# Edge ranges, squares, kernel sums and gates in another order in the first part of a two-layer graph kernel

**Trace summary.** The page is one execution under the profiler, slowest core; times in us unless marked ns, Lnnn a source line. Parts: engine busy times, 40 slices in busy tenths (PEclk is TensorE's granted clock), DMA queues, the critical chain, the costliest instruction groups (busy, mean ns, idle before and its releaser), DMA issues.

```text
span 863.0 us, 10928 instructions
## 1 busy us (share of the span) xinstructions
PE 816.1 (95%) x4055; PEld 656.4 (76%) x4055; DVE 535.3 (62%) x752; ACT 240.8 (28%) x446; POOL 148.5 (17%) x96
## 2 busy tenths in 40 slices
PE   2999999998999999999998999999689999999997
PEld 1999757866657777775785878898579988888896
DVE  6977999945969999998458533339651112421112
ACT  3051222313522101324025342123443231432310
POOL 2110001021010000003200270030344240334310
PEclk9999999797999999899999999999779999999999
DMA  7832779976677777852040230000052311222001
GB/s 242 233 50 44 213 235 344 333 179 141 196 176 280 237 242 224 274 167 98 1 156 2 98 97 1 1 2 1 5 196 93 98 50 49 97 97 80 17 0 59
DMA packets 64211, 110.21 MB, mean 128 GB/s; under 512 B 6815, under 2 KB 16412, under 8 KB 64172
## 3 DMA queue, kind: packets, MB, share of 16 engines
q1 hardware_dynamic: 54476, 96.71, 33.9%
q0 software_dynamic: 6912, 7.70, 5.7%
q10 hardware_dynamic: 2784, 5.27, 1.7%
HBM read 105.81 MB, written 1.28 MB: 124 GB/s over the span
## 4 chain that ended last, share of the span: by engine, by line
PE 90%; DVE 6%; issue 1%; ACT 1%; DMA 1%; POOL 0%; DVEq 0%; SPq 0%; POOLq 0%
PE bank L1291 56%; PE bank L1703 13%; PE bank L1370 6%; PE bank L1476 4%; PE bank L1493 3%; PE bank L1487 2%; PE bank L1470 2%; PE bank L1300 1%; DMA slot<-in_x 1%; DVE st L873 1%; PE bank L1503 1%; DVE slot L868 1%; PE bank L1307 1%; DVE slot L1096 0%; DVE tmp L885 0%
## 5 line engine op out<-in xcount | busy, mean ns | idle before, releaser
L993 DVE SCALAR_TENSOR_TENSOR weights<-weights,att 128x2048 f32<-128x2048 f32 x116 | 263.3, 2346 | 4.2 <-DMA weights<-in_L_gnn_basis 3.5
L1291 PE MATMUL bank<-half,ew_hi 128*128 128x314 f32 (+1 forms) x512 | 113.0, 310 | 2.1 <-POOL ew_lo L550 2.1
L1272 DVE CAST hid_hi<-slot 128x626 fp32r<-128x626 f32 x32 | 15.8, 493 | 159.4 <-ACT slot L829 159.4
L1291 PE MATMUL bank<-AT,slot 125*128 125x312 f32 (+1 forms) x400 | 105.9, 426 | 0.8 <-ACT slot L693 0.8
L1291 PEld LDWEIGHTS bank<-AT,slot 125*128 125x128 f32 x400 | 75.5, 189 | 31.0 <-ACT slot L693 1.1
L550 POOL TENSOR_TENSOR ew_lo<-weights,ew_hi 128x1024 fp32r<-128x1024 f32 x28 | 69.3, 2495 | 133.4 <-ACT ew_hi L811 133.4
L1291 PEld LDWEIGHTS bank<-half,ew_hi 128*128 128x128 f32 x512 | 87.6, 191 | 5.6 <-issue 2.9
L1291 PE MATMUL bank<-weights,slot 128*125 128x512 f32 (+5 forms) x306 | 87.3, 450 | 0.3 <-ACT slot L581 0.3
L581 ACT ACTIVATE slot<-bank 128x312 f32<-128x312 f32 (+6 forms) x88 | 43.8, 526 | 155.7 <-PE bank L1291 130.1
L1291 PE MATMUL bank<-half,ew_lo 128*128 128x312 f32 (+1 forms) x256 | 79.0, 309 | 0.0
L829 ACT ACTIVATE slot<-bank,eb_now 128x312 f32<-128x312 f32 x64 | 33.2, 522 | 155.7 <-PE bank L1291 155.7
(11 more groups left out here) (289 smaller groups left out, 1140.5 us busy)
## 6 DMA issues: line engine op xcount, KB each, us to landing
weights<-in_L_gnn_basis SPq DMA_DIRECT2D x60, 1024.0 KB, 5.5
weights<-in_L_ffn_W SPq DMA_DIRECT2D x32, 512.0 KB, 4.5
weights<-in_L_mix_kqv_w SPq DMA_DIRECT2D x1, 3072.0 KB, 10.3
weights<-in_w_qkvT SPq DMA_DIRECT2D x3, 1024.0 KB, 5.2
slot<-slot POOLq DMA_DIRECT2D x10, 250.0 KB, 5.8
weights<-in_L_mix_mlp_w ACTq DMA_DIRECT2D x2, 1024.0 KB, 16.7
weights<-in_L_gnn_root ACTq DMA_DIRECT2D x2, 1024.0 KB, 9.7
slot<-in_row_mlp_b POOLq DMA_DIRECT2D x1, 1250.0 KB, 33.7
```

The source lines that it names most:

```text
L993: ins = dve.scalar_tensor_tensor(wrel[layer][r], wmat(at), att[:, layer, r, b:b + 1], wrel[layer][r], ALU.mult, ALU.add)
L1291: ins = pe.matmul(out, a, b, start=i == 0, stop=i == len(pairs) - 1)
```

**Old kernel.**

| | before |
|---|---|
| median of 3 runs | 864.59 us (864.5 to 866.36) |
| the profiled execution's own time | 864.79 us |
| its span | 863.0 us |
| PE busy | 816.1 us (95%) |
| DVE busy | 535.3 us (62%) |
| ACT busy | 240.8 us (28%) |
| the chain that ended last | PE 90%, DVE 6%, issue 1%, ACT 1%, DMA 1% |

**Computes.**

```python
xn = _layernorm(x, axis=-1)
x = x + gnn(xn, edge_index, edge_type, ...) + mix(xn)
# mix:
h = layernorm(xn, n1_g, n1_b)
k, q, v = split(h @ kqv_w + kqv_b, 3)
def prm_exp(x, w):
    xd = sum(x * x, axis=-1) / 2.0
    return exp(x @ w.T - xd) / sqrt(256)
kp, qp = prm_exp(k, w), prm_exp(q, w)
D = einsum('btm,bm->bt', qp, sum(kp, axis=1))
kptv = einsum('btn,btm->bnm', v, kp)
y = einsum('btm,bnm->btn', qp, kptv) / (D + 1e-8)
y = v + (y @ proj_w + proj_b)
h2 = layernorm(y, n2_g, n2_b)
h2 = gelu(h2 @ mlp_w1 + mlp_b1) @ mlp_w2 + mlp_b2
# gnn: gate = sigmoid(x_j @ gate_w[r]), one gate per row and relation
#      w[r] = sum over b of att[r, b] * basis[b], 30 bases of 512 x 512
```

**Patch.**

1. DVE computes the edge ranges ahead of the row statistics of x. The statistics move to ACT, which sums x and the squared differences by accumulation. The row factors (`row_factors`) follow on DVE after the first adjacency block, and each of the two sets of transposes (hT, xnT) moves one block later.
2. DVE adds the four 128-row parts of the squares into one (`sum_squares`) between sums of bases, and the half squares take one product per tile for four.
3. The kernel sums ks alternate with the products kptv on PE, in two banks; xdq and the transposes qpT are put in another place.
4. The gates of layer 1 stand after the second of the five h2T transposes, not ahead of the first; ACT takes its square roots in another order.

Some semaphores are also merged (not shown); before that, `PSUM_ORDER` and `ACT_READS` follow the new order of the stages.

```diff
-A_BLOCK = [("A0", 0), ("A1", 0), ("A", 0), ("A", 4), ("A", 8)]
+A_BLOCK = [("A0", 0), ("A0", 4), ("A2", 0), ("A", 0), ("A", 4)]
...
-sqrt_for(0, 0)
+act.wait_ge(S("x_in"), 32)
+for j in range(TT):
+    ins = act.activation(xn[:, j, :], x[:, j, :], ACT.Copy, accum_out=x_sum[:, j:j + 1])
+link(ins)
+link(act.activation(x_mean, x_sum, ACT.Copy, scale=-1.0 / H))
+for j in range(TT):
+    ins = act.activation(xn[:, j, :], x[:, j, :], ACT.Square, bias=x_mean[:, j:j + 1], accum_out=x_sum[:, j:j + 1])
+link(ins)
+act.activation(sd[0:P, :], x_sum, ACT.Sqrt, bias=eps[0:P, 0:1], scale=1.0 / H).then_inc(S("x_std"), 1)
 act.wait_ge(S("h_var"), 1)
 act.activation(sd[0:P, :], hv, ACT.Sqrt, bias=eps[0:P, 1:2]).then_inc(S("h_std"), 1)
 for j in range(TT):
...
 adjacency_out(0)
+adjacency_out(1)
...
-adjacency_out(1)
+adjacency_out(2)
 transposed("xnT", xnT)
-for j in range(2, TT):
+for j in range(3, TT):
     adjacency_out(j)
...
 act.activation(col(5)[:, :, 0:N], col(6)[:, :, 0:N], ACT.Square).then_inc(S("sqq"), 1)
+def kptv_out(stage, n):
+    copy_out(stage, 0, vtkp[:, 2 * n:2 * n + 2, :], B(stage)[:, :].rearrange("p (k m) -> p k m", k=2))
+
+copy_out("ks", 0, ksum, B("ks")[:, 0:2])
+act.wait_ge(S("sqq"), 1)
+kptv_out("kptvA", 0)
 exps("wq", "xdq", qp, xdq)
+kptv_out("kptvB", 1)
...
-copy_out("ks", 0, ksum, B("ks")[:, 0:2])
-for n in range(2):
-    copy_out("kptv", n, vtkp[:, 2 * n:2 * n + 2, :], B("kptv", n)[:, :].rearrange("p (k m) -> p k m", k=2))
...
+def h2_columns(stage, n, j):
+    act.wait_ge(S("psum_full"), filled(stage, n + 1))
+    for k in range(KT):
+        ins = act.activation(col(5)[:, k, P * j:P * j + P], B(stage, n)[:, P * k:P * k + P], ACT.Identity,
+                             scale=colvec("n2_g", k), bias=colvec("n2_b", k))
+    ins.then_inc(S("act_read"), 1)
+
+sqrt_of_tile("yn_row", 1, 0)
+for j in range(2):
+    sqrt_of_tile("yn_row", 1, j + 1)
+    h2_columns("h2Ta", j, j)
+sqrt_of_tile("yn_row", 1, 3)
+sqrt_of_tile("yn_row", 1, 4)
+copy_out("gate1", 0, gates[:, 0, :, :], B("gate1")[0:P, 0:2 * TT].rearrange("p (j r) -> p j r", r=2), ACT.Copy)
+for j in range(2, TT):
+    h2_columns("h2Tb", j - 2, j)
...
+link(dve.tensor_copy(dstf, edges[:, 1, :]))
+for j in range(TT):
+    ins = dve.tensor_scalar(gez[:, j, :], dstf, float(P * j), None, ALU.is_ge)
+link(ins)
+dve.tensor_copy(pres[:, TT - 1, :], gez[:, TT - 1, :])
+dve.tensor_tensor(pres[:, 0:TT - 1, :], gez[:, 0:TT - 1, :], gez[:, 1:TT, :], ALU.subtract).then_inc(S("presence"), 1)
 link(dve.tensor_copy(srcf, edges[:, 0, :]))
-link(dve.tensor_copy(dstf, edges[:, 1, :]))
 link(dve.tensor_copy(relf, edges[:, 2, :]))
 link(dve.tensor_scalar(relf, relf, 0.0, 1024.0, ALU.not_equal, ALU.mult))
 link(dve.tensor_tensor(relf, relf, dstf, ALU.add))
 for j in range(TT):
-    dve.tensor_scalar(keyf[:, j, :], relf, -float(P * j), None, ALU.add)
-    link(dve.tensor_scalar(gez[:, j, :], dstf, float(P * j), None, ALU.is_ge))
-for j in range(TT - 1):
-    dve.tensor_tensor(pres[:, j, :], gez[:, j, :], gez[:, j + 1, :], ALU.subtract)
-dve.tensor_copy(pres[:, TT - 1, :], gez[:, TT - 1, :]).then_inc(S("presence"), 1)
-dve.wait_ge(S("x_in"), 32)
+    ins = dve.tensor_scalar(keyf[:, j, :], relf, -float(P * j), None, ALU.add)
+link(ins)
 dve.wait_ge(S("consts"), 1)
-for j in range(TT):
-    ins = dve.bn_stats(st[0:P, j, :], x[:, j, :])
-link(ins)
-for j in range(TT):
-    ins = dve.bn_aggr(mv[0:P, j, :], st[0:P, j, :])
-ins.then_inc(S("ln_var"), 1)
-norms[0] += 1

...
 def row_factors():

-    dve.wait_ge(S("ln_std"), 1)
+    dve.wait_ge(S("x_std"), 1)
     link(dve.reciprocal(rs[0:P, :], sd[0:P, :]))
-    mean, var = (mv[0:P, :, i:i + 1].rearrange("p j o -> p (j o)") for i in range(2))
-    link(dve.tensor_tensor(hv, var, rs[0:P, :], ALU.mult))
-    link(dve.scalar_tensor_tensor(nmr, mean, -1.0, rs[0:P, :], ALU.mult, ALU.mult))
+    link(dve.scalar_tensor_tensor(hv, x_sum, 1.0 / H, rs[0:P, :], ALU.mult, ALU.mult))
+    link(dve.tensor_tensor(nmr, x_mean, rs[0:P, :], ALU.mult))
     dve.tensor_tensor(hv, hv, rs[0:P, :], ALU.mult).then_inc(S("h_var"), 1)
     dve.wait_ge(S("h_std"), 1)
     dve.reciprocal(hv, sd[0:P, :]).then_inc(S("h_rs"), 1)
...
 dve.tensor_copy(rng_i[0:1, 0:10], rt2).then_inc(S("ranges"), 1)
-row_factors()
 dve.wait_ge(S("ranges"), 1)
...
+    if j == 0:
+        row_factors()
...
-sum_bases(0, 0, 43)
+def sum_squares(sq, ready):
+    dve.wait_ge(S(ready), 1)
+    link(dve.tensor_tensor(sq[:, 0:2, 0:N], sq[:, 0:2, 0:N], sq[:, 2:4, 0:N], ALU.add))
+    dve.tensor_tensor(sq[:, 0, 0:N], sq[:, 0, 0:N], sq[:, 1, 0:N], ALU.add).then_inc(S("sq_sum"), 1)
+
+sum_bases(0, 0, 23)
+sum_squares(col(4), "sqk")
+sum_bases(0, 23, 28)
+sum_squares(col(5), "sqq")
+sum_bases(0, 28, 35)
 dve.wait_ge(S("psum_full"), filled("D", 1))

 dve.tensor_scalar(rD, B("D")[0:P, 0:TT], 256e-8, None, ALU.add).then_inc(S("D_out"), 1)
 dve.wait_ge(S("D_out"), 1)
 link(dve.reciprocal(rD, rD))
-sum_bases(0, 43, 44)
...
-sum_bases(0, 44, 2 * NB)
+sum_bases(0, 38, 2 * NB)
...
-    if j == 0:
+    if j == 1:
         to_cols("hT", row(3), "h_row")
-    if j == 1:
+    if j == 2:
         to_cols("xnT", xn, "xn_row")
...
+
+def half_squares(xd, squares, summed):
     bk = claim(pe, xd)
-    pe.wait_ge(S(ready), 1)
-    for j in range(TT):
-        ins = group(bk[0:P, j:j + 1], [(squares[:, k, P * j:P * j + P], eps[:, 2:3]) for k in range(KT)])
+    pe.wait_ge(S("sq_sum"), summed)
+    for j in range(TT):
+        ins = group(bk[0:P, j:j + 1], [(squares[:, 0, P * j:P * j + P], eps[:, 2:3])])
     ins.then_inc(S("psum_full"), 1)

 pe.wait_ge(S("act_read"), READ0["kq"] + 8)
-features("wk", "xdk", col(5), col(4), "sqk")
+features("wk", col(5))
+half_squares("xdk", col(4), 1)
 pe.wait_ge(S("act_read"), READ0["kq"] + 16)
-features("wq", "xdq", col(6), col(5), "sqq")
+features("wq", col(6))
+pe.wait_ge(S("act_read"), READ0["wk"] + 5)
+pe.wait_ge(S("v_bias"), 80)
+bs, bk = claim(pe, "ks"), claim(pe, "kptvA")
+for c in range(2):
+    for j in range(TT):
+        ks = pe.matmul(bs[:, c:c + 1], kp[:, j, 128 * c:128 * c + 128], ones[0:P, 0:1], start=j == 0, stop=j == TT - 1)
+        ins = pe.matmul(bk[:, M * c:M * c + M], row(3)[:, j, 128 * c:128 * c + 128], kp[:, j, :], start=j == 0, stop=j == TT - 1)
+        if c == 1 and j == TT - 1:
+            ks.then_inc(S("psum_full"), 1)
+            ins.then_inc(S("psum_full"), 1)
+half_squares("xdq", col(5), 2)
+bk = claim(pe, "kptvB")
+for k in (2, 3):
+    ins = group(bk[:, M * (k % 2):M * (k % 2) + M], [(row(3)[:, j, 128 * k:128 * k + 128], kp[:, j, :]) for j in range(TT)])
+ins.then_inc(S("psum_full"), 1)
 for j in range(TT):
     bk = claim(pe, "qpT", j)
     pe.wait_ge(S("act_read"), READ0["wq"] + j + 1)
     for c in range(2):
         ins = pe.transpose(bk[:, P * c:P * c + P], qp[:, j, 128 * c:128 * c + 128], ident[0:P, 0:P])
     ins.then_inc(S("psum_full"), 1)
...
-pe.wait_ge(S("act_read"), READ0["wk"] + 5)
-bk = claim(pe, "ks")
-for c in range(2):
-    ins = group(bk[:, c:c + 1], [(kp[:, j, 128 * c:128 * c + 128], ones[0:P, 0:1]) for j in range(TT)])
-ins.then_inc(S("psum_full"), 1)
-pe.wait_ge(S("v_bias"), 80)
-for n in range(2):
-    bk = claim(pe, "kptv", n)
-    for k in (2 * n, 2 * n + 1):
-        ins = group(bk[:, M * (k % 2):M * (k % 2) + M], [(row(3)[:, j, 128 * k:128 * k + 128], kp[:, j, :]) for j in range(TT)])
-    ins.then_inc(S("psum_full"), 1)
...
-small_rows("gate1", xnT, gate_w[:, 0, :, :], 2)
-to_cols("h2T", row(3), "yn_row")
+for j in range(TT):
+    if j == 2:
+        small_rows("gate1", xnT, gate_w[:, 0, :, :], 2)
+    tile_to_cols("h2Ta" if j < 2 else "h2Tb", j if j < 2 else j - 2, j, row(3), "yn_row")
```

More of the change, by code:

```diff
@@ L38 @@
 ROWS = {"ffn_b2": 4}
-PSUM_ORDER = [("rng", 1), ("A0", 4), ("hT", 5), ("A1", 4), ("xnT", 5), ("A", 12),
[2 rows of a table removed]
+PSUM_ORDER = [("rng", 1), ("A0", 8), ("hT", 5), ("A2", 4), ("xnT", 5), ("A", 8),
+              ("kq", 16), ("v", 5), ("wk", 3), ("xdk", 1), ("wq", 3),
+              ("ks", 1), ("kptvA", 1), ("xdq", 1), ("kptvB", 1), ("qpT", 5), ("D", 1), ("pv", 2), ("proj", 5),
[1 row of a table added]
               ("m2", 5), ("Z1", 16), ("h1T", 8), ("gate2", 1), ("h1r", 5), ("Z2", 16), ("o2", 5),
@@ L92 @@
     _at += _c
-ACT_READS = [("A0", 4), ("hT", 5), ("A1", 4), ("xnT", 5), ("A", 12), ("kq", 16), ("v", 5), ("xdk", 1), ("wk", 5), ("xdq", 1), ("wq", 5),
[1 row of a table removed]
+ACT_READS = [("A0", 8), ("hT", 5), ("A2", 4), ("xnT", 5), ("A", 8), ("kq", 16), ("v", 5), ("xdk", 1), ("wk", 5), ("ks", 1), ("kptvA", 1), ("xdq", 1), ("wq", 5),
[1 row of a table added]
              ("Z1", 16), ("h1T", 8), ("gate2", 1), ("h1r", 5), ("Z2", 16), ("xfT", 5), ("hf", 2),
@@ L282, in gps_two_layers @@
         hv = small[0:P, 988:993]
+        x_sum, x_mean = small[0:P, 976:981], small[0:P, 981:986]
         nmr = small[0:P, 1000:1005]
@@ L477, in _ @@
             pool.wait_ge(S("xn_row"), 5)
-            add_to(x, I["row_mlp_b2"].partition_broadcast(P).unsqueeze(1).to_broadcast([P, TT, H]), "x_bias1")
```

(101 more changed lines are left out.)

**Effect.** Change in run time: -2.2%.

The changed kernel takes 845.21 us (843.48 to 845.7, four runs) against 864.55 us of the kernel before (864.19 to 866.36, four runs): a ratio of 0.9776, with a 95% interval of 0.9755 to 0.9798, or 19.3 us less. The profiled execution took 843.48 us, its span is 841.7 us.

A forecast was written before the change was run, and what follows sets the result against it. In the first 215 us the bound was PE, the DVE chains that start it and the second layernorm's waits. Savings of 4.2 + 7.1 + 2 + 3 + 5 = 21 us gave 844 us, range 838 to 853.

The forecast's parts named there:

- The half squares: Half squares xdk and xdq on PE: 4.42 and 5.03 us fall to about a quarter, 7.1 us less.
- The clock: PE's clock, fallen around xdk and ks, may stay up with fewer single-column products; 3 us less.
- The sums ks hidden among the products: On PE, the kernel sums ks hide among the products kptv; perhaps 2 us less.
- The gates: From the gates' start to m1, 14.1 us with about 5 us of waiting; gates between the transposes save 5 us.
- The start: Adjacency on PE starts near 13.6 instead of 19.30, 5.7 us less; 4.2 us remain after 1.5 for row factors.
- the 1.5 us: Cost of the row factors coming back between blocks 1 and 2, where no transposes cover them any more.
- a lead of 4.2 us: What remains of the earlier adjacency start: 5.7 us less 1.5 us for the row factors.
- the gain would pass through: DVE's deferred sums end around 381 us, o2 wants them near 391, so the gain before m1 reaches the end.

**Why the prediction was right, and which of its terms were wrong.**

The prediction was 844 us (838 to 853), and faster; measured were 845.21 us after 864.55, 19.3 us less where 21 were forecast. The outcome has two main causes. First and most, the half squares: with 10 single-column products (as the profile counts them) on PE in place of 40 for each, and DVE adding up the squares beside it. With this part alone put back the kernel took 855.58 us, 10.4 us more. Second, the gates among the transposes of the second layernorm: put back alone, 850.58 us, 5.4 us more. With the start alone put back it took 847.5 us, 2.3 us more; with the kernel sums apart 845.31 us, the same. These add up to 18.1 of the 19.3 us. The medians are not good to 1 us (the four runs with the half squares put back took 851.71 to 859.09), so the rest stays open; what the merged semaphores are worth by themselves was not run.

Point by point, by the lead that the changed kernel has over the one before at each stage of one profiled execution of each:

- **The half squares, forecast at 7.1 us: right.** The products took a quarter of the time: xdk 1.01 us for 4.28, xdq 1.01 for 5.03, together 7.3 less. DVE's additions took 2.3 us each and ended ahead of both uses.
- **The clock, forecast at 3 us: right in kind, too small.** The products of wq took 8.7 us instead of 10.4, and ks with kptv 11.0 instead of 15.4, all with PE at 2.4 GHz (granted clock 1.00) where it had been at 0.50 to 0.85 in the windows shown. That is 6.1 us; a later dip in pv gave 1.7 back, 4.5 net. The run with the half squares put back shows what brought the clock down: its 40-product stages were followed by windows at 0.73 and 0.54, and other products, unchanged, took 4.7 us longer. So the squares are worth some 7 us by count and about 4 by the clock. The Trainium skill, page "TensorE: Matmul & The Clock Gate", section "What's actually happening", says that "the default state is throttled, and activity releases the throttle"; the trace agrees in that the clock of the kernel before, fallen behind xdk (0.51 from 150 to 152 us), rose again (1.00 from 152 us) while PE ran the products of wq.
- **The sums ks hidden among the products, forecast at 2 us: wrong.** A pair of alternating products took 0.655 us, 0.215 more than the large one alone, which is what a product of ks costs by itself. What ks and kptv gained is the clock's.
- **The gates, forecast at 5 us of waiting: right in size, not in kind.** From proj to m1 passed 16.1 us instead of 22.8, 6.7 less. PE's waits between the transposes had been 3.4 us, and they went, since ACT takes the square roots of the later tiles ahead of the gates' copy, and the gates fill the time until DVE has the third tile. The other 3.3 us are gates (4.3 us for 5.8) and transposes at a higher clock. That part is not the order's alone: with the new order, but with the start or the half squares put back, the gates ran at the lower clock (6.1 and 6.0 us), and proj to m1 took 18.4 and 18.3 us. So the new order is worth between 4.4 and 6.7 us by the traces, and 5.4 by the medians.
- **The start, forecast at 5.7 us less 1.5: wrong.** The first 5.7 were nearly right, 5.41 us earlier at the first one-hots. At kq 0.29 us were left. The step that failed is that only the row factors, which no transposes cover any more, would cost anything (the 1.5 us). Six places did, by the starts and ends in the two timelines, the moved transposes taken out: block 1 0.2 us, the pause before block 2 0.7, block 2 1.8, the pause before block 3 0.5, block 4 1.6, the pause before block 5 0.4, in all 5.1 (unrounded).

The largest two have one cause, and I had not looked at it: GpSimd adds two biases to x by DMA, the first when the rows of x are normalised, the second when the first has landed. In the kernel before the two issues fell at 20.5 us, early in block 1, where PE was still slow, and at 54.5 us, at the end of block 2, largely under the transposes xnT. With the row factors later they fall at 41.7 and 68.1 us, into blocks 2 and 4. The timeline of the changed kernel, 30 to 50 us:

```profile
41.71 3.35 POOL L477 DMA_DIRECT2D slot<-in_row_mlp_b  x1 [34.82 <-ACT slot L602]
...
42.31 1.44 DVE L987 TENSOR_SCALAR slot<-slot,small 125x250 f16<-125x250 f16 x1
42.51 1.41 DVE L986 TENSOR_SCALAR slot<-slot,small 125x625 f16<-125x625 f16 x1
...
43.81 0.75 PE L1396 MATMUL bank<-slot 125*125 125x312 f16 x4 [0.72 <-DVE slot L987]
...
45.16 5.02 PE L1396 MATMUL bank<-slot 125*125 125x312 f16 x36 [0.61 <-DVE slot L987]
```

While GpSimd issues, one-hots of 0.28 and 0.38 us take up to 1.4 us, and PE runs dry. With the issue delayed past the adjacency the blocks took 8.76 and 6.62 us without a gap and kq started at 79.65; with the biases behind v's, at 79.26. Against 83.28, the mean of four executions with the changed start, these are 3.6 and 4.0 us, all that the forecast missed (a lead of 4.2 us would have put kq at 80.1). It did not pay by itself: these two kernels took 871.79 and 852.56 us, since v's biases, or the bases, then came late. The Trainium skill, page "SBUF — State Buffer", section "SBUF: two separate sides", says that VectorE, in some forms of operation, and GpSimd share a pair of ports that one of them holds alone. The rows above agree only in that VectorE is held up while GpSimd issues: single compares took 1.4 us and were not held for the whole 3.35 us, and that the ports are the cause no run here shows.

Block 1 hid another loss. It took 24.25 us (13.89 to 38.14) without any such issue in it, and 24.05 with one in the kernel before, since PE's first products ran at half speed: 8 in the 2 us from 14, 17 in the 2 us from 20. The length of that stretch varies: in five other executions with the changed start block 1 took 23.3 to 24.1 us. That an earlier start puts more of block 1 into it is a guess that no run tests.

What of the start reaches the end is not settled to the last microsecond. In four executions with the changed start kq begins at 82.84 to 84.03 us, in two with the old one at 84.11 and 84.32, so about 1 us is gained there; the medians give 2.3 us, with overlapping intervals, and in the one execution profiled with the start put back the difference arose in clock dips behind the denominators. Neither comes up to 4.2.

Six of DVE's sums of bases were put off behind m1, and the forecast had all of them end at 381 us, ten before stage o2 wants them. That the gain would pass through was right, but nothing was to spare. The sums ended at 387.3 us and the split of them that o2 waits for at 393.7; o2's products began at 393.8, their first weight load after a wait of 0.6 us for it. In the kernel before that split ended 8.2 us ahead of o2 (404.5 and 412.7), so the change has used up that slack.

The right total is in part luck. The forecast's terms add up to 21.3. Counted up to m1 in the two profiled executions, 3.9 us too much for the start and 2 for ks stand against 1.5 too little for the clock net, 1.7 for the gates, 0.2 for the squares and 0.6 of smaller waits ahead of pv.

**What to carry to other kernels.**

Count single-column products twice, once for their own time and once for the products behind them that run at a lower clock: here about 7 us and 4. An earlier start is worth what is left of it where the next long PE-bound stage begins; before forecasting it, list everything that is triggered by the work that moves, transfers issued by GpSimd above all, and look at what these now run beside.

**What was not expected of the hardware.**

- Issuing one DMA of 1,250 KB from GpSimd (3.05 and 3.35 us in the changed kernel) stretched VectorE's f16 compares from 0.28 and 0.38 us to between 1.25 and 1.47 us each, four in a row at the first such issue and three at the second.
- A single-column product put between products of 256 columns cost as much as alone, 0.215 us.
- A dip of PE's clock behind a row of small products can move without a change in time: with ks apart it came in the window from 155 us (0.66), in the changed kernel in that from 170 us (0.69), and kq to proj took 95.2 us in both.
- The granted clock reads 1.00 from the beginning of the trace, though the first one-hot products took twice their later time; the speed there is to be read from the products.
